# A selective scan on four engines: one decay buffer moved to SBUF, a sigmoid, a convolution and several small steps re-ordered

**Profiler page.** One profiled execution on the slowest core, in us unless ns is written; L12 is line 12 of the kernel. 1 busy time (PEld: TensorE's weight loads), 2 busy tenths in 40 slices (PEclk: granted clock), 3 DMA queues, 4 the chain that ended last, 5 costly groups with the idle time before them and its releaser, 6 DMA issues.

```text
span 415.1 us, 6871 instructions; the slowest of 8 cores (405.9 to 415.1 us)
## 1 busy us (share of the span) xinstructions
PE 329.0 (79%) x2754; PEld 258.8 (62%) x2754; DVE 169.9 (41%) x370; ACT 117.2 (28%) x313; POOL 85.4 (21%) x137
## 2 busy tenths in 40 slices
PE   7999694977689889895963476477696898899997
PEld 7979474866578455553540332344492896689996
DVE  0756987899966111100000000000469556606101
ACT  1757369555501210101000000000242002335230
POOL 1911364447610100000000000000374103000000
PEclk9986688698999999998797866886996999999999
DMA  7939982899999699999999999999999500000000
GB/s 195 295 109 265 300 310 58 262 271 339 346 335 359 229 322 316 329 338 340 332 340 337 341 341 328 324 352 304 223 224 221 128 0 0 3 0 2 0 2 15
DMA packets 17579, 94.79 MB, mean 228 GB/s; under 512 B 3940, under 2 KB 5451, under 8 KB 9484
## 3 DMA queue, kind: packets, MB, share of 16 engines
q1 hardware_dynamic: 17548, 94.35, 73.3%
HBM read 94.15 MB, written 0.20 MB: 227 GB/s over the span
## 4 chain that ended last, share of the span: by engine, by line
PE 43%; DVE 21%; DMA 20%; issue 7%; ACT 4%; SPq 3%; POOL 1%; DVEq 0%; ACTq 0%
PE ps L1582 40%; DMA arena<-in_e_w 19%; DVE arena L1295 6%; DVE arena L1287 3%; SPq L599 3%; PE ps L1828 1%; ACT ps L979 1%; DMA arena<-in_patches 1%; PE ps L1590 1%; POOL arena L773 1%; ACT arena L1030 1%; DVE arena L574 1%; DVE stats L1154 1%; DVE arena L1417 0%; DVE arena L1168 0%
## 5 line engine op out<-in xcount | busy, mean ns | idle before, releaser
L1582 PE MATMUL ps<-arena 128*32 128x192 f32 (+14 forms) x1936 | 198.6, 409 | 57.3 <-issue 34.7
L1582 PEld LDWEIGHTS ps<-arena 128*32 128x32 f32 (+11 forms) x1936 | 142.0, 137 | 97.8 <-issue 82.8
L1582 PE MATMUL ps<-arena,ident 128*128 128x196 f32 (+2 forms) x220 | 55.9, 411 | 17.1 <-POOL arena L773 13.2
L1417 DVE TENSOR_TENSOR arena<-ps,arena 128x48 f32<-128x48 f32 x32 | 6.7, 208 | 137.3 <-PE ps L1828 136.7
L1582 PEld LDWEIGHTS ps<-arena,ident 128*128 128x128 f32 (+2 forms) x220 | 45.4, 228 | 25.8 <-POOL arena L773 16.8
L1582 PE MATMUL ps<-ident 128*128 128x128 f32 x438 | 57.1, 284 | 1.6 <-POOL ident L728 1.6
L1582 PEld LDWEIGHTS ps<-ident 128*128 128x128 f32 x438 | 53.5, 197 | 4.8 <-issue 2.9
L773 POOL TENSOR_TENSOR arena<-arena 128x784 f32<-128x784 f32 x23 | 43.3, 1881 | 50.4 <-DVE arena L1295 22.0
L1030 ACT ACTIVATE arena<-arena 128x48 f32<-128x48 f32 x32 | 7.3, 243 | 137.3 <-DVE arena L1417 137.2
L1295 DVE TENSOR_TENSOR_SCAN arena<-ps,arena 128x784 f32<-128x784 f32 x24 | 42.6, 1780 | 3.6 <-ACT ps L979 3.6
L979 ACT ACTIVATE ps<-arena 128x192 f32<-128x192 f32 x96 | 34.8, 411 | 10.6 <-DVE arena L1295 10.5
(11 more groups left out here) (204 smaller groups left out, 189.2 us busy)
## 6 DMA issues: line engine op xcount, KB each, us to landing
arena<-in_e_w SPq DMA_DIRECT2D x63, 1152.0 KB, 28.0
arena<-bc_rows SPq DMA_DIRECT2D x8, 784.0 KB, 9.0
arena<-in_mlp_w SPq DMA_DIRECT2D x10, 576.0 KB, 15.9
arena<-in_e_w SPq DMA_DIRECT2D x2, 576.0 KB, 38.1
arena<-in_patches SPq DMA_DIRECT2D x2, 294.0 KB, 5.5
arena<-in_tok_w SPq DMA_DIRECT2D x2, 288.0 KB, 4.2
arena<-in_fwd_w_in SPq DMA_DIRECT2D x1, 576.0 KB
arena<-in_bwd_w_in SPq DMA_DIRECT2D x1, 576.0 KB
```

Source lines behind the costliest of these rows:

```text
L1582: return pe.matmul(dst, lhsT, rhs, start=start, stop=stop)
```

**Old kernel.**

| what | before |
|---|---|
| time, median of 3 runs (lowest, highest) | 417.15 us (416.77, 430.98) |
| the profiled execution: its time, and the span of its slowest core | 416.8 us, 415.1 us |
| spans of the 8 cores in it | 405.9 to 415.1 us |
| busy: PE, DVE, ACT, POOL | 79%, 41%, 28%, 21% |
| chain that ended last: PE, DVE, DMA, issue | 43%, 21%, 20%, 7% |
| L1295, the scan | 24 x 1780 ns |
| L1287, the multiply by B | 22 x 961 ns |
| L773, the multiply by C on POOL | 23 x 1881 ns |
| L979, the decay on ACT (4 for each unit) | 96 x 411 ns |
| 63 loads of expert weights | 1152 KB each |

**Computes.**

```python
xconv = _silu(conv_b + sum(conv_w[:, k] * xp[:, k:k + L, :] for k in range(4)))
proj = xconv @ W_x.T                       # -> dtr (12), B (16), C (16)
dt = softplus(dtr @ W_dt.T + b_dt)
A = -exp(A_log)
def step(h, inp):
    u, d, b, c = inp
    dA = exp(d[..., None] * A)             # the decay
    h = dA * h + (d * u)[..., None] * b[:, None, :]
    y = einsum('bdn,bn->bd', h, c)
    return h, y
y = (scan(step) + xconv * D) * _silu(z)
out = y @ W_out.T                          # forward and backward, summed, then layer norm
```

**Patch.** Unit 7's decay goes into SBUF, over the diagonal matrices of the first direction's convolution, and so no longer waits for the scan of unit 5; units 8 and 9 wait for the PSUM buffers as the new order gives them. The sigmoid of the second direction moves from behind the decay of unit 6 to behind that of unit 7 and the copy of du. The step matmuls move from unit 4 to 3, several z steps by one or two units later, the output matmuls of the first direction from unit 12 to 14. The first convolution of the second direction comes ahead of the second pair of B rows, and the halves of x are spread otherwise. The last C multiply on POOL (unit 22) comes in two halves. Three loads of expert weights get another condition: one waits for the scan of unit 7, and one for the sum of unit 14 where it waited for that of unit 12; the wait for the last z matmul now ends at unit 13, not 11.

```diff
-AT_TANH, AT_X, AT_PROJ_PE, AT_PROJ, AT_STEP_PE, AT_STEP, AT_RATIO = 2, 2, 2, 4, 4, (5, 5, 6), 6
+AT_TANH, AT_X, AT_PROJ_PE, AT_PROJ, AT_STEP_PE, AT_STEP, AT_RATIO = 2, 2, 2, 4, 3, (5, 5, 6), 7
-AT_SQUARE = (7, 9)
+AT_SQUARE = (8, 10)
-AT_Z_PE, AT_Z, AT_ZS = ((1, 6, 7), (8, 10, 11)), ((3, 7, 8), (9, 11, 12)), ((4, 8, 9), (10, 12, 13))
-AT_OUT_PE, AT_OUT_NEXT = 12, (17, 19)
+IN_SBUF = 7
+AT_Z_PE, AT_Z, AT_ZS = ((1, 6, 8), (10, 11, 13)), ((3, 8, 9), (11, 12, 14)), ((3, 9, 10), (12, 13, 15))
+AT_OUT_PE, AT_OUT_NEXT = 14, (17, 19)
...
         def decay_of(at):
+            if at == IN_SBUF:
+                return flat(tap_diag[0])[:, 0:WIDE]
             return psum[DECAY[at % 2] // 2][:, 0:WIDE]
...
             pair_load(EARLY_SLOTS)
+            sp.wait_ge(scanned, IN_SBUF + 1)
             w1_load(EARLY_SLOTS + 1)
             s_z.wait_filled(sp, 2 * DC - 1)
             w2_load(EARLY_SLOTS + 1)
             w1_load(EARLY_SLOTS + 2)
             sp.wait_ge(du_ready, 4)
             sp.wait_ge(dA_ready, UNITS)
-            sp.wait_ge(summed, UNITS + 1)
+            sp.wait_ge(summed, AT_OUT_PE + 1)
             w2_load(EARLY_SLOTS + 2)
...
-                pool.wait_ge(scanned, at + 1)
+                pool.wait_ge(scanned, at + (1 if at != IN_SBUF - 1 else 2))
                 if at in POOL_WAITS:
                     pool.wait_ge(pool_may_go, POOL_WAITS.index(at) + 1)
-                pool.tensor_tensor(hbuf[:, at % SLOTS, :], hbuf[:, at % SLOTS, :],
-                                   flat(c_rows[p]), ALU.mult)\
-                    .then_inc(times_c, 1)
+                n = 1 if at < ALL_UNITS - DVE_UNITS - 1 else 2
+                for half in range(n):
+                    some = slice(half * WIDE // n, (half + 1) * WIDE // n)
+                    v = hbuf[:, at % SLOTS, some]
+                    ins = pool.tensor_tensor(v, v, flat(c_rows[p])[:, some], ALU.mult)
+                    if half < n - 1:
+                        ins.then_inc(pool_half, 1)
+                ins.then_inc(times_c, 1)
...
-                if at >= 2:
-                    act.wait_ge(scanned, at - 1)
+                if at == IN_SBUF:
+                    s_cv.wait_taken(act, 2 * DC - 1)
+                elif at >= 2:
+                    act.wait_ge(scanned, at - (1 if at != IN_SBUF + 2 else 3))
...
-                if at % UNITS < 2:
+                if at % UNITS < 2 or at == IN_SBUF:
                     act.activation(steps_of(dA)[:, :, (TOKENS - 1) * s], ident[:, 0:QUAD * IMAGES], ACT.Copy, scale=0.0)
...
                 if at == 1:
-                    x_half(1, 2)
+                    x_half(1, 1)
...
                 if at < 2:
                     times_B(at + 1)
-                if at == 0:
-                    x_half(1, 1)
+                if at == 1:
+                    x_half(1, 2)
...
                 if at in POOL_WAITS:
                     own.wait()
+                    if at > 1:
+                        dve.wait_ge(*((x_ready, 2 * DC) if at == 2 else (du_ready, 3)))
                     dve.nop().then_inc(pool_may_go, 1)
...
-                if at < ALL_UNITS - DVE_UNITS:
+                if at < ALL_UNITS - DVE_UNITS - 1:
                     pe.wait_ge(times_c, at + 1)
                 for j in range(QUAD):
+                    if at == ALL_UNITS - DVE_UNITS - 1 and j % 2 == 0:
+                        pe.wait_ge(*((pool_half, 1), (times_c, at + 1))[j // 2])
...
+            pe.wait_ge(times_b, 1)
+            convolved(1, 0)
             b_rows_out(1)
-            pe.wait_ge(times_b, 1)
-            for c in range(DC):
+            for c in range(1, DC):
                 convolved(1, c)
```

More of the change, by code:

```diff
@@ L505, in build_tower @@
         x_tanh, x_ready, z_tanh = sem("x_tanh"), sem("x_ready"), sem("z_tanh")
-        pool_may_go = sem("pool_may_go")
+        pool_may_go, pool_half = sem("pool_may_go"), sem("pool_half")
         ratio_ready, squares_ready = sem("ratio_ready"), sem("squares_ready")
```

**Estimate beforehand.** DVE sets the pace in the scans (about 82 us for 24 units), expert weights bound the time until about 294 us. Gains of 3.4, 1.0, 0.8, 0.5 and 0.5 sum to 6.2 us, less 0.7: 5.5 us, so 411.6 us (407 to 415.5).

**Outcome.** New time over old: 0.9951, so close to no change.

| | before | after |
|---|---|---|
| time, median of 20 runs each | 417.23 us | 414.87 us |
| ratio of the undisturbed runs, 95% interval | | 0.9951 (0.993 to 0.9972) |
| spans of the 8 cores in the profiled execution | 405.9 to 415.1 us | 406.1 to 414.8 us |

By the ratio the change saves 2.0 us (0.49% of 417.23; the medians in the table differ by 2.4 us), where 5.5 us were forecast. The highest of the single runs (430.98 us before, 426.43 us after) are disturbed ones, which the ratio leaves out.

What follows compares the result with a forecast made beforehand.

Steps and rivals of the forecast that it cites:

- the later z steps some 0.8 of the 1.1 us at unit 10: Idle of DVE ahead of the scan of unit 10, ended by a decay: moving z steps later wins some 0.8 of 1.10 us.
- The 3.93 us at unit 7: DVE's largest idle, ended by the copy of du: 3.35 us of ACT work run under other steps, 3.4 us won.
- 1.0 us by the step matmuls one unit earlier: DVE's 1.04 us idle ahead of the scan of unit 6, ended by a decay: earlier step matmuls win 1.0 us.
- 0.5 us by the convolution and the halves of x: Start of the scans: the moved convolution and the halves of x win about 0.5 us.
- 0.5 us by the last C multiply in halves: End of the scans: the C multiply in halves wins about 0.5 us of PE's wait.
- Does it reach the end: Expert weights bound the time until about 294 us; their whole stream moves forward because the Mamba events it awaits come earlier.
- let the queue run empty: Strongest way to the other side: later load conditions empty the DMA queue in the scans' second half, some 8 us; 420 us.
- The 0.7 us taken off for losses: Deduction from the 6.2 us sum for what is lost before the end, leaving 5.5 us.

**Why the prediction was wrong.**

The forecast was 411.6 us (407 to 415.5), 5.5 us below before. Measured were 414.87 us beside 417.23 us, 2.0 us below by the ratio of 0.9951. The time lies inside the range, near its upper end, but the gain is well under half of the one forecast.

**The main cause.** The change moved the last z matmul of the second direction from unit 11 to unit 13 in PE's order, behind the sums of unit 12. Those wait for the y bank, which DVE frees by the third gating behind the scan of unit 13. The z tanh, the decay of unit 15 and the copy of du stand behind it on ACT, and DVE needs the copy for unit 16. The stretch from scan 14 to 15 grew from 3.54 to 7.51 us (medians of 8 cores), slightly more than unit 7 had won. On the one core whose granted TensorE clock stayed at 1.00 it took 5.20 us, so the order costs some 1.7 us by itself and up to 2.3 us more where the clock is low during the sums. With that one matmul moved one unit earlier the stretch took 3.53 to 3.55 us on all cores and the kernel 413.28 us, beside 416.6 us for the change on the same chip; with the late z steps alone in the kernel before, the kernel took 418.7 us beside 415.51 us. POOL's wait for rows of C, some 3.6 us, is there with and without the stall and is not its cause.

**The step that failed.** The prediction counted "the later z steps some 0.8 of the 1.1 us at unit 10" as won. It looked at the wait that they leave and not at the one that they join, for which it had no term. Measured, they cost 4.0 us between scans 14 and 15 and 0.27 us behind. Nor did the 0.8 us come: from scan 8 to 14 the median fell by 0.06 us, from 21.34 to 21.28 us. On the slowest core the 1.10 us ahead of unit 10 is gone, but on three of the other cores 0.86 to 0.94 us of wait for a decay stand there. The order was in the diff and the gating's wait in the kernel's text; what had to be asked of the new place, between which waits it stands on PE and what is behind it on ACT, wasn't asked.

**The 3.93 us at unit 7: right.** The prediction said that ACT would copy du at once, and that two table loads and the sigmoid, 3.35 us, would run under the scan of unit 7 and B multiplies, with about 0.5 us left ahead of unit 8 or 9: 3.4 us won. ACT now copies du at 57.15 us and loads at 57.51 us, unit 8 waits 0.27 us, and the stretch from scan 6 to 8 fell from 9.17 to 5.49 us: 3.68 us. But the decay in SBUF and the later sigmoid alone, in the kernel before, took it to a ratio of 0.9972 only, with 1.37 us won in the same stretch and 1.04 us lost behind. There ACT waited 2.64 us for the step matmuls, still one unit later, and a z step stood ahead of the second table load. The prediction booked the 3.4 us for the decay alone; they need these other moves too.

The price of the loads was taken from the rows: from the start of a load to that of the next function 1.29 us. The Trainium skill, in "ScalarE: Activation LUTs", section "What ACT_TABLE_LOAD costs", gives 1283 ns for the load and about 1380 ns for a drain, some 2.66 us a switch. The trace agrees on the load (1283 ns on the page of the profile) and shows nothing of the drain: the copy of du starts at 57.15 us and takes 0.34 us, the load starts at 57.51 us, its sigmoid at 58.80 us. By measurement a switch costs half of that figure here.

**1.0 us by the step matmuls one unit earlier: right in kind.** From scan 3 to 6 the median fell from 9.07 to 8.22 us: 0.85 us. No run has this move alone; what it does for unit 7 (above) comes on top of it.

**0.5 us by the convolution and the halves of x: wrong.** The median from scan 0 to 3 rose from 14.62 to 15.27 us. With that order put back, the rest of the change kept, four cores took 12.90 us there and three took 15.2 us. The clock goes with it. All cores that took 15.2 us or more, in either order, had a granted clock of 0.50 from 32 to 36 us, and the one core of the change that stayed at 1.00 took 13.03 us. With the last z matmul moved and the new order kept, one more core stayed at 1.00 and took 13.97 us, 0.93 us of it in one DVE multiply that took 1.49 us, not 0.56, while POOL multiplied. So at a clock of 1.00 the new order won nothing: it cost 0.1 us, and in one case 1.1 us. With it, over four profiles, 17 of 32 cores took 15.2 us or more; that the order itself lowers the clock is not shown. Putting it back changed nothing that can be measured in the time (414.72 us; ratio 0.9969, the change's is 0.9951).

**0.5 us by the last C multiply in halves: right.** From the start of the last pair of scans to the last gating it took 7.16 or 7.17 us before and 6.64 to 6.66 us after, on all 8 cores. The halves are the only edit in this stretch, but no run has them alone.

**Does it reach the end: mostly.** The later conditions on three loads didn't let the queue run empty: on the slowest core the DMA share was 0.96 to 1.02 in every 8 us from 76 to 124 us. With the late z matmul cured, the last scans started 3.75 us earlier and the time fell by 3.3 us. The 0.7 us taken off for losses was of the right size, but sat on top of a term with the wrong sign.

**Not forecast.** POOL now waits for the x of the second direction at unit 2, which the diff adds and the forecast has no term for. By the traces this is worth some 1.4 us from scan 0 to 3: with the old order of the convolution the stretch took 14.26 us without the wait and 12.90 us with it, and on cores at a clock of 0.50, 16.3 to 16.6 and 15.2 us. No run has the wait alone. This also bears on where the 2.0 us of the slowest core come from. The sum of the medians gives 0.4 us up to the last scans and 0.5 us at the end. But the two slowest cores of before took 16.6 us from scan 0 to 3, and in the three profiled kernels without the wait 6 of 24 cores took 16.3 us or more, while in the five profiles with it none of 40 took over 15.5 us. That the slowest core gained there what the medians don't show is argued, not shown.

**What to carry to other kernels.**

When a step moves to another place in an in-order engine, the idle it leaves is half of the account: read which wait stands just ahead of its new place, and what stands behind it on the next engine. A step that nobody needs soon becomes urgent when a decay or a copy that the slowest engine needs is queued behind it. And a won idle is booked only when the next one of the same kind is looked up: here "the multiply by B waits for the copy of du" was in the page before and after with 4.5 and 5.0 us, at another unit.

**What the runs showed of the hardware.**

**A low clock of TensorE nearly doubled a stall's tail.** In the kernel after, the line from gating to z tanh is the same on all cores, but DVE's idle is 4.39 us on core 0 and 2.06 us on core 7. PE had been idle for 3.67 us ahead of it on both; from there to the z tanh it took 4.95 us on core 0 and 2.60 us on core 7. Timelines of PE and the window that follows (its third number from the end is the granted clock), core 0, then core 7:

```profile
83.08 0.99 PE L1595 MATMUL ps<-arena 128*128 128x196 f32 x2 [3.67 <-DVE arena L1313]
83.86 2.82 PE L1595 MATMUL ps<-arena,ident 128*128 128x196 f32 x8
86.48 1.51 PE L1595 MATMUL ps<-arena 96*128 96x196 f32 x4
...
84.00:88.00 4.00, 4.00 (x14) 4.00 (x13) 1.97 (x2) 0.00 (x0) 0.34 (x2) 0.50 1.04 287
```

```profile
82.29 0.57 PE L1595 MATMUL ps<-arena 128*128 128x196 f32 x2 [3.67 <-DVE arena L1313]
82.70 1.49 PE L1595 MATMUL ps<-arena,ident 128*128 128x196 f32 x8
84.03 0.83 PE L1595 MATMUL ps<-arena 96*128 96x196 f32 x4
...
84.00:88.00 4.00, 4.00 (x27) 4.00 (x26) 1.95 (x3) 3.07 (x10) 0.55 (x1) 1.00 1.04 264
```

From 84 to 88 us the granted clock was 0.50 on core 0, that is 1.2 GHz, and 1.00 on core 7, that is 2.4 GHz. With the same idle one core fell to the low level, while PE still idled (0.90 from 80 to 82 us, 0.50 from 82 to 84), and the other did not, and of the 8 cores of after one only had the short stall (5.20 us from scan 14 to 15; the others 6.54 to 7.54). With the late z steps alone in the kernel before, five of 8 cores had it. Why fewer of them do in the kernel after is not shown.

**A DVE operation with two SBUF inputs stood still while POOL multiplied.** The three multiplies that finish x of the second direction, before on core 7 and POOL's C multiply beside them:

```profile
46.79 2.55 DVE L1219 SCALAR_TENSOR_TENSOR arena<-arena 128x196 f32<-128x196 f32 x3
```

```profile
46.51 2.06 POOL L773 TENSOR_TENSOR arena<-arena 128x784 f32<-128x784 f32 x1 [2.10 <-DVEq L1328]
```

and after, on core 0, where POOL waits until they are done:

```profile
46.75 0.90 DVE L1230 SCALAR_TENSOR_TENSOR arena<-arena 128x196 f32<-128x196 f32 x3
```

```profile
47.87 1.84 POOL L781 TENSOR_TENSOR arena<-arena 128x784 f32<-128x784 f32 x1 [3.80 <-DVEq L1341]
```

The three take 0.90 us, not 2.55 (one of the three took 2.00 us, the others 0.35), and POOL's multiply 1.84 us, not 2.06; before, the chain of waits has 1.20 us of "issue" among them, from 47.51 to 48.71 us, until POOL's multiply had ended at 48.57 us. With the order of the convolution as before and POOL's wait in place, the common value from scan 0 to 3 was 12.90 us, with the wait left out 14.26 us: 1.36 us, though the two kernels differ in other parts of the change too. The Trainium skill says in "GPSIMD Engine Reference", section "Key points", that GpSimd shares its SBUF interfaces with VectorE, with contention where VectorE has two SBUF inputs; the trace agrees, with the 2.55 against 0.90 us.
